# Two score maxima ahead of the root chain, and the pixel gather ahead of the moments, in a two-layer MetaFormer kernel

### What is the reference?

```python
x = x + conv0(ln_c(x))                 # layer 0
t = to_tokens(x); t = t + ffn0(ln_t(t)); x = from_tokens(t)
x = x + lrn(ln_c(x))                   # layer 1: x / (2 + 1e-4 * box5x5(sum_c x*x)) ** 0.75
t = to_tokens(x); t = t + ffn1(ln_t(t)); x = from_tokens(t)

def conv0(x):                          # on 3x3 patches, 9 pixels of 96 channels each
    y = einsum(patches, w_mask) / (x_norm * w_norm)     # 512 vectors, 9 pixels
    idx = argmax(y over vectors and pixels)
    max_sim, max_ch, max_col = y[idx], idx // 9, idx % 9
    sim_map_max = y[max_ch]                             # 9 similarities of that vector
    max_act = patches[:, max_col]                       # the pixel that won
    integrate = max_act * max_sim + w_mask[max_ch] * (1 - max_sim)
    h = leaky_relu(concat(integrate, sim_map_max) @ w_i1.T + b_i1, 0.2)
    vcs = tanh(h @ w_i2.T + b_i2)
    h2 = relu(vcs @ w_l1.T + b_l1) @ w_l2.T + b_l2
    return fold(einsum(h2, w_conv))

def ffn(x):                            # hidden width 384; q_mul rounds to float8 e5m2, q_acc to float16
    h = relu(q_acc(q_acc(q_mul(x) @ q_mul(W1).T) + q_mul(b1)))
    return q_acc(q_acc(q_mul(h) @ q_mul(W2).T) + q_mul(b2))
```

### Which lines change?

On VectorE the maxima of the first two scores of a step move from behind the rest of the root chain to ahead of it. On GpSimd `gather_pixel` moves from behind `moments` to ahead of it.

```diff
@@ VectorE, body(k)
                 if k.f3 is not None:
                     mlp_input(k.f3, k.p, between)
+                scores(0, 2)
                 run(between)
-                scores(0, 2)
                 if k.f3 is not None:
                     leaky(k.f3)
                 scores(2, WIN_TURN)
@@ GpSimd, body(k)
                 if k.columns is not None:
                     tile_columns(k)
-                if k.stats is not None:
-
-                    moments(k.stats, k.q)
                 if k.f1 is not None:
                     gather_pixel(k.f1, k.p)
+                if k.stats is not None:
+                    moments(k.stats, k.q)
```

More of the change, by code:

```diff
@@ L1141, in body @@
                     tile_columns(k)
+                if k.f1 is not None:
+                    gather_pixel(k.f1, k.p)
                 if k.stats is not None:
                     moments(k.stats, k.q)
-                if k.f1 is not None:
-                    gather_pixel(k.f1, k.p)
             nc.gpsimd.memset(row[:], 0.0)
```

### What does the profiler show before the change?

One profiled execution on the slowest core, in us unless ns is written; L12 is line 12 of the kernel. 1 busy time (PEld: TensorE's weight loads), 2 busy tenths in 40 slices (PEclk: granted clock), 3 DMA queues, 4 the chain that ended last, 5 costly groups with the idle time before them and its releaser, 6 DMA issues. The chain is left out here.

```text
span 3767.6 us, 82608 instructions
## 1 busy us (share of the span) xinstructions
PE 3077.9 (82%) x17928; PEld 1692.5 (45%) x17928; DVE 3086.9 (82%) x11127; ACT 2897.7 (77%) x7558; POOL 2548.4 (68%) x3993
## 2 busy tenths in 40 slices
PE   5888888888888888888888888888888788888755
PEld 2444444444444444444444444444444444444432
DVE  6888888888888888888888898888888888888631
ACT  0444888888788777878878787888878787888877
POOL 2555777777777667767766776776777666777653
PEclk9999999999999999999999999999999999999855
DMA  2111111111111111111111111121111111111000
GB/s 82 45 44 35 53 54 59 55 58 55 52 56 55 58 50 53 59 49 55 59 49 55 58 55 51 57 62 51 56 57 53 50 59 49 59 57 50 23 29 33
DMA packets 64737, 197.81 MB, mean 53 GB/s; under 512 B 11391, under 2 KB 14632, under 8 KB 64168
## 3 DMA queue, kind: packets, MB, share of 16 engines
q1 hardware_dynamic: 53928, 172.76, 14.2%
q0 software_dynamic: 10240, 18.89, 2.0%
HBM read 134.60 MB, written 57.02 MB: 51 GB/s over the span
## 5 line engine op out<-in xcount | busy, mean ns | idle before, releaser
L422 PE MATMUL banks<-wcT,xc 128*128 128x512 f32 x2304 | 1253.6, 648 | 140.7 <-DVE mx L772 98.3
L556 ACT ACTIVATE ffn_hid<-banks 128x384 f16<-128x384 f32 x2304 | 1027.0, 487 | 308.7 <-PE banks L399 284.4
L772 DVE TENSOR_REDUCE mx<-banks 128x1 f32<-128x512 f32 x1152 | 770.5, 683 | 235.4 <-PE banks L422 227.3
L399 PE MATMUL banks<-ffn_xT,w1q 128*128 128x384 bf16 x2304 | 684.0, 350 | 182.2 <-ACT ffn_hid L556 136.9
L1044 POOL TENSOR_TENSOR ffn_f<-ffn_y,b2q 128x864 f16<-128x864 f16 x256 | 469.4, 1833 | 417.7 <-DVE nb L757 318.9
L422 PEld LDWEIGHTS banks<-wcT,xc 128*128 128x128 f32 x2304 | 427.1, 203 | 386.3 <-issue 191.2
L399 PEld LDWEIGHTS banks<-ffn_xT,w1q 128*128 128x128 bf16 x2304 | 230.2, 100 | 801.4 <-ACT ffn_hid L556 589.6
L863 DVE TENSOR_SCALAR ffn_hid<-ffn_hid,b1q 128x1152 f16<-128x1152 f16 x768 | 414.1, 550 | 127.5 <-ACT ffn_hid L556 127.3
L1047 POOL TENSOR_TENSOR x<-x,ffn_f 128x864 f32<-128x864 f32 (+1 forms) x256 | 472.3, 1845 | 66.3 <-POOL ffn_f L1044 66.1
L590 ACT ACTIVATE ffn_x<-x,cols 128x96 fp8e5<-128x96 f32 x1152 | 461.3, 456 | 0.0
L556 ACT ACTIVATE ffn_y<-banks 128x480 f16<-128x480 f32 (+1 forms) x512 | 257.2, 531 | 229.0 <-PE banks L407 227.2
(11 more groups left out here) (147 smaller groups left out, 4446.3 us busy)
## 6 DMA issues: line engine op xcount, KB each, us to landing
xt<-x_tok_in SPq DMA_DIRECT2D x128, 432.0 KB, 3.2
xc<-x_chan_in SPq DMA_DIRECT2D x128, 432.0 KB, 3.7
out_tok<-x SPq DMA_DIRECT2D x128, 432.0 KB
win<-x_tok_in,xrow POOLq DMA_INDIRECT x128, 2.6
wrow<-vector_table,vidx POOLq DMA_INDIRECT x128, 2.7
shift<-shift_in SPq DMA_DIRECT2D x1, 960.0 KB, 5.0
vector_table<-wtab SPq DMA_DIRECT2D x1, 384.0 KB, 2.9
w1raw<-w_in SPq DMA_DIRECT2D x1, 288.0 KB, 5.7
```

The source lines that it names most:

```text
L399: last = pe.matmul(bank[:, 0:GW], w1q[:, ffn.layer, c * P:(c + 1) * P], ffn.xT[:, g * GW:(g + 1) * GW], start=True, stop=True)
L422: last = pe.matmul(ps_score[score_bank(j)], xc[p][:, j, :], wcT[:, :], start=True, stop=True)
L556: return nc.scalar.activation(dst, src, ACT.Copy)
L772: nc.vector.tensor_reduce(mx[p][:, j:j + 1], ps_score[score_bank(j)], AX.X, ALU.max).then_inc(score_taken, 1)
```

### What were the times without the change?

| what | before |
|---|---|
| time, median of 3 runs | 3780.42 us (3753.78 to 3787.37) |
| time of the profiled execution | 3769.97 us |
| its span | 3767.6 us |
| granted TensorE clock, mean | 0.934 |
| PE busy | 3077.9 us (82%) |
| DVE busy | 3086.9 us (82%) |
| ACT busy | 2897.7 us (77%) |
| POOL busy | 2548.4 us (68%) |

### What did the forecast say?

The prediction took PE's wait for inp at each step's end, behind the first root link's wait for args, as the bound. 3.25 less 0.77 us, times 128 steps, adds 320 us: 4100 us, likely between 3950 and 4200.

### What happened to the run time?

Change in run time: +8.4%.

With the change the kernel takes 4094.1 us (median of 10 runs, 4082.85 to 4097.01) beside 3779.61 us before (10 runs): a ratio of 1.0838, 95% interval 1.0811 to 1.0866, so 8.4% slower.

A forecast was written before the change was run, and what follows sets the result against it.

The forecast's parts named there:

- the stall: VectorE's first root link, ahead of inp, waits for args and stands about 3.25 us later in each step.
- the moments: On GpSimd behind xrow, the issue and the gather: 4.30 us, so args lands near 2028.8 us.
- The gain of the earlier maxima: PE's 98.3 us wait for the maxima comes back, 0.77 us in each of 128 steps.
- The strongest way to the other side: PE and ScalarE far enough ahead that later waits absorb the stall: near 3690 us; chance 0.04 of over 1% faster.

### Why was the prediction right?

The prediction was 4100 us and the time 4094.1 us. The direction and the mechanism were right, and the runs show them. That the sum came so close is partly luck: the stall was forecast too long, and against that stood a gain that was smaller and a price that was left out.

**The main cause of the loss is that GpSimd issues in order, and its gather waits for `xrow`**, the row number that VectorE works out late in the step. Put first, the gather keeps the moments, and `args` at their end, from being made while VectorE is still choosing the pixel: `args` was done 4.65 us after `xrow` in one step of the trace after, and 1.65 us after it in one before. On VectorE the first link of the root chain, which waits for `args`, stands ahead of `inp`, the input of the small network, and PE waits for `inp`. With the gather first and nothing else changed, the kernel took 4096.15 us, the whole loss (4094.1 us with the full change, 3779.61 before). With the full change but the first root link moved from ahead of `inp` to behind the two maxima, it took 3805.27 us, and PE's wait for `inp` fell from 296.0 to 36.9 us. So the late `args` does its harm almost only through that one link.

**The stall was forecast too long.** The prediction put the link 3.25 us later in each step, taking 4.30 us for the moments from the kernel before. Measured, VectorE's idle time ahead of the link rose from 36.3 to 279.0 us, 1.9 us in each of 128 steps; in one step it was 2.38 us, beside 0.19 us in one before. The term that was mis-sized is the moments: from 2014.41 to 2017.15 they took 2.74 us. They no longer ran beside VectorE's work on the hidden layer, beside which their operations took longer (the last section has the durations). A smaller miss went the other way: the gather began 0.87 us after `xrow`, where 0.46 us was forecast.

**The gain of the earlier maxima was mis-sized.** The prediction gave back 98.3 us, the whole of PE's wait for the maxima, as 0.77 us in each step. The wait fell to 71.9 us, by 26.4 us, and from 102 times to 18: many short waits went, and a few long ones, 4.0 us each on average, stayed. In the trace before, 17 waits of over 1 us make up 64.9 of the 98.3 us, so there was no 0.77 us to gain in most steps. Nor is the fall shown to be the doing of the maxima: with the gather alone put first, and the maxima in their old place, the wait was 61.9 us. The maxima ahead of the root chain, with GpSimd's old order, made the kernel slower, 3821.78 us beside 3786.78 for the kernel before in the same set of runs, ratio 1.0087. They hold back the end of the root chain, on which GpSimd starts its step; its wait for that chain's last link rose from 318.9 to 467.6 us. The prediction counted the wait that ends sooner, not the one that ends later.

**The clock was left out of the sum.** PE's busy time grew by 138.5 us for the same work, at a mean granted clock of 0.887 in place of 0.934. With two more matmuls put ahead of PE's wait for `inp`, the clock was 0.941 and the time 3984.33 us, 110 us less, though the wait for `args` stayed. So part of the loss is paid after the stall, at 1.2 GHz; the 110 us, about a third, are an estimate of it. Another, from the length of the steps, is lower: the 11 steps after in which the clock stood at 1.00 throughout took 27.54 us (median, from one transpose of `inp` to the next), the 70 such steps before 25.53 us. That would be 2.01 us of stall, 257 us in 128 steps, and leave some 60 us of the span's 314.7, an estimate. How the loss divides stays open between these figures. In one step after, the granted clock was 0.50 from 2019.80 to 2023.20, behind a stretch in which PE was busy 0.20 us of 2.92. The Trainium skill, "TensorE: Matmul & The Clock Gate", Part 1 (the HAM clock gate), says that the clock follows how busy PE has been of late, between 1.2 and 2.4 GHz. The trace agrees, by the two levels and by the clock that rose when PE was given work in the wait.

**The sum.** Forecast: 3.25 us of stall less 0.77 us, in 128 steps, about 320 us. Measured on PE: 224.8 us more wait for `inp`, 47.0 us less for the maxima and `ffn_xT`, and 138.5 us more busy time, 316.3 us of the span's 314.7. So the stall came out about 191 us shorter than its forecast of 416 us, and the clock (138.5 us) and the smaller gain (47.0 us, not 98.3) nearly made up for that. The close sum is luck; the path from the gather to `inp` is not.

The strongest way to the other side, that later waits take up the stall, didn't happen: PE's waits for the maxima and `ffn_xT` took up at most 47.0 us of 224.8.

### What carries over to other kernels?

An early issue of a transfer on an in-order engine is only free if what it waits for is ready when the engine gets there; look at what that transfer waits for, and at what stands behind it. When a chain of small links is woven into other work, find the one link that waits for another engine and see what stands behind it: here moving the first root link from ahead of `inp` to behind the maxima brought back 289 of 314.5 us with all else as it was. A wait's total over the span is not a gain in each step: look at how many times it occurs, and at its longest ones, before it is divided by the steps. And a stall of TensorE can cost more than its length when the granted clock falls behind it, as it did here.

### What did the runs show of the hardware that was not expected?

The same small GpSimd operations ran at two speeds. One of the moments' steps, an elementwise product of 128x27 elements (busy us, mean ns, idle us before), in the kernel before and in the kernel after:

```profile
L1006 POOL TENSOR_TENSOR var<-ss,inverse_c 128x27 f32<-128x27 f32 x133 | 50.7, 381 | 10.4
```

```profile
L1006 POOL TENSOR_TENSOR var<-ss,inverse_c 128x27 f32<-128x27 f32 x133 | 32.6, 245 | 10.4
```

The 381 ns are a mean of both speeds. In the trace before, 94 of the 133 ran for over half of their time beside VectorE's operations on the hidden layer (L863 and L869, on f16 and uint16 elements, 0.43 to 0.51 us each in one step) and took 439 ns on average; the other 39 took 243 ns. After, only 2 of 133 ran beside them, and took 440 ns. It isn't VectorE's work as such: with the first root link moved behind the maxima, 16 of these products ran for over half of their time beside VectorE's maxima and took 242 ns. The Trainium skill, "GPSIMD Engine Reference", section 1 (Specifications), says that GpSimd shares its SBUF interfaces with VectorE and contends with some of its instructions. The trace agrees, with 439 ns beside the one kind of VectorE operation and 242 ns beside the other; what it is in the operations on the hidden layer that makes the difference, no run here shows.

The other was how far a stall reaches. In the step after that is told of above, the clock was still 1.00 in the 2.92 us of which PE stood idle all but 0.20, waiting for `inp`, and fell only 2.06 us after PE was at work again, so the price of that stall shows in the matmuls of the next part of the step, not in the wait.
